# Two attention layers with feed-forwards: query conversions one stage per step, and last norms on ScalarE

**Profiler page.** How to read it: one execution, slowest core, us unless ns; L and a number is a source line. 1 busy time by engine, 2 the same in 40 slices (tenths; PEclk the granted TensorE clock), 3 DMA queues, 4 the chain that set the end, 5 groups by cost and what they waited for, 6 DMA issues and landing times.

```text
span 481.9 us, 9589 instructions
## 1 busy us (share of the span) xinstructions
PE 377.4 (78%) x3069; PEld 246.0 (51%) x3069; DVE 358.9 (74%) x1191; ACT 269.2 (56%) x542; POOL 157.9 (33%) x343
## 2 busy tenths in 40 slices
PE   2776999999997468999627789999999843982547
PEld 1543666666654247989602246666665421431147
DVE  7786999999944464574276799999999353798882
ACT  3362777767775146234211267777777822598950
POOL 2552432475441569100173326453433010000000
PEclk9996999999999559999955599999999975996959
DMA  6363444243220022164215012221110000000002
GB/s 198 102 222 108 140 123 117 81 122 110 66 64 7 11 78 60 42 224 160 66 45 142 12 36 80 80 60 52 49 49 4 3 1 1 1 0 0 0 1 87
DMA packets 53381, 33.75 MB, mean 70 GB/s; under 512 B 4924, under 2 KB 50236, under 8 KB 53332
## 3 DMA queue, kind: packets, MB, share of 16 engines
q1 hardware_dynamic: 49132, 29.51, 20.5%
q0 software_dynamic: 1024, 2.10, 1.4%
q10 hardware_dynamic: 3176, 1.54, 1.1%
HBM read 15.86 MB, written 10.09 MB: 54 GB/s over the span
## 4 chain that ended last, share of the span: by engine, by line
PE 57%; DVE 15%; issue 10%; ACT 7%; DMA 4%; POOL 3%; ACTq 2%; SPq 1%; DVEq 0%; POOLq 0%
PE ps L931 11%; PE ps L898 10%; PE ps L918 9%; PE ps L1198 4%; PE ps L1189 4%; DVE mx L820 4%; PE ps L1438 3%; PE ps L1422 3%; DMA qstack<-mt 2%; DVE am L1328 2%; PE ps L970 2%; PE ps L1017 1%; PE ps L956 1%; DVE kstack L1346 1%; PE ps L947 1%
## 5 line engine op out<-in xcount | busy, mean ns | idle before, releaser
L820 DVE TENSOR_REDUCE mx<-ps 128x2 f32<-128x512 f32 x256 | 172.6, 681 | 22.4 <-PE ps L918 22.0
L664 ACT ACTIVATE ex<-ps 128x512 f32<-128x512 f32 x256 | 137.7, 603 | 26.0 <-PE ps L898 24.3
L918 PE MATMUL ps<-kstack,qstack 122*128 122x256 bf16 x512 | 90.3, 293 | 5.7 <-DVE mx L820 4.4
L898 PE MATMUL ps<-qstack,kstack 128*128 128x256 bf16 x512 | 79.8, 277 | 9.4 <-DMA qstack<-mt 6.4
L931 PE MATMUL ps<-ex,vpad 128*32 128x256 f32 x1024 | 68.5, 385 | 0.1
L918 PEld LDWEIGHTS ps<-kstack,qstack 122*128 122x128 bf16 x512 | 46.0, 102 | 30.9 <-DVE mx L820 21.6
L898 PEld LDWEIGHTS ps<-qstack,kstack 128*128 128x128 bf16 x512 | 45.9, 99 | 28.2 <-ACT ex L664 11.5
L931 PEld LDWEIGHTS ps<-ex,vpad 128*32 128x32 f32 x1024 | 26.7, 109 | 24.8 <-issue 10.7
L604 POOL DMA_INDIRECT ctxt<-ys_d,gslot x16 | 15.7, 979 | 49.0 <-DMA ys_d<-on 45.2
L1411 PE MATMUL ps<-c,w3t 128*128 128x512 f32 x48 | 23.6, 648 | 10.3 <-ACT w L1303 10.3
L611 POOL TENSOR_SCALAR xn<-x,nw,nmr 128x128 f32<-128x128 f32 x32 | 14.2, 451 | 50.4 <-DVE nmr L773 43.1
(11 more groups left out here) (202 smaller groups left out, 648.4 us busy)
## 6 DMA issues: line engine op xcount, KB each, us to landing
qstack<-qparts SPq DMA_DIRECT2D x94, 64.0 KB, 2.3
kstack<-kd SPq DMA_DIRECT2D x30, 192.0 KB, 3.0
w<-in_L_ffn_W SPq DMA_DIRECT2D x16, 256.0 KB
kd<-c SPq DMA_DIRECT2D x6, 512.0 KB, 2.8
kd<-c SPq DMA_DIRECT2D x6, 384.0 KB, 3.7
ot<-xs_d SPq DMA_DIRECT2D x23, 64.0 KB, 1.8
ys_d<-on SPq DMA_DIRECT2D x23, 64.0 KB, 1.7
out<-x SPq DMA_DIRECT2D x4, 256.0 KB, 2.2
```

Of the source, the lines that this page charges most:

```text
L664: C.activation(ex[:, n % 4, r, :, :], st_bank[u % 3][:, :].rearrange("p (k q) -> p k q", k=2), ACT.Exp, scale=ISQ).then_inc(sm("exp_done"), 1)
L820: V.reduce_max(mx[:, n % 2, :, r, p], a_bank[u % 3][:, :].rearrange("q (t k) -> q t k", t=2), AX.X).then_inc(sm("red_done"), 1)
L898: last = T.matmul(st_bank[u % 3][:, S * t:S * t + S], kstack[:, b % RING, r, s, P * t:P * t + P], qstack[:, b % RING, s, :], start=(t == 0 ...
L918: last = T.matmul(a_bank[u % 3][:, S * t:S * t + S], qstack[0:MROW, n % RING, p, P * t:P * t + P], kstack[0:MROW, n % RING, r, p, :], star ...
```

**Starting point.**

- median of 3 executions: 482.21 us (482.04 to 483.21)
- profiled execution, time and span: 483.92 us, span 481.9 us
- TensorE busy: 377.4 us (78%)
- VectorE busy: 358.9 us (74%)
- ScalarE busy: 269.2 us (56%)
- GpSimd busy: 157.9 us (33%)

**Computes.**

```python
x = x + _L0_xattn_ref(_layernorm(x), ctx, ctx, w_out, b_out)      # 16 heads, softmax(q k / sqrt(8)) v, then w_out
x = x + _L0_ffn_ref(_layernorm(x), Wr, W1, W2)                    # top-1 of 8 experts, gelu
x = x + _L1_xattn_ref(_layernorm(x), ctx, ctx, W_Q, b_Q, W_K, b_K, W_V, b_V, W_O, b_O)
x = x + _L1_ffn_ref(_layernorm(x), w_gate, w_up, w_down)          # x is (8, 256, 128) float32

def _L1_xattn_ref(x_q, x_k, x_v, W_Q, b_Q, W_K, b_K, W_V, b_V, W_O, b_O):
    Q = (x_q @ W_Q + b_Q).reshape(B, L, H, dk).transpose(0, 2, 1, 3)
    K = (x_k @ W_K + b_K).reshape(B, S, H, dk).transpose(0, 2, 1, 3)
    V = (x_v @ W_V + b_V).reshape(B, S, H, dk).transpose(0, 2, 1, 3)
    scores = jnp.einsum('bhld,bhsd->bhls', Q, K) / jnp.sqrt(jnp.float32(dk))
    attn = jax.nn.softmax(scores, axis=-1)
    ctx = jnp.einsum('bhls,bhsd->bhld', attn, V)
    return ctx.transpose(0, 2, 1, 3).reshape(B, L, H * dk) @ W_O + b_O

def _L1_ffn_ref(x, w_gate, w_up, w_down):
    def act_qdq(x):      # one scale for the whole tensor
        scale = jnp.maximum(jnp.max(jnp.abs(x)) / qmax, 1e-12)
        return jnp.clip(jnp.round(x / scale), -qmax - 1.0, qmax) * scale
    x = act_qdq(x)
    up = act_qdq(x @ lpbq_dequant(w_up).T)
    gate = act_qdq(x @ lpbq_dequant(w_gate).T)
    gate = act_qdq(gate * fixed_qdq_u16(jax.nn.sigmoid(gate)))
    return act_qdq(gate * up) @ lpbq_dequant(w_down).T
```

**Change tried.** In layer 1 only (but for the load of Exp's table, which a one-column activation at the end of the experts stage brings forward). The conversion of batches 1 and 2 is cut into four stages (transpose; projection and first part; each of the two subtractions with its part), one in each of the steps (-2, 3) to (-2, 6) and (-1, 1) to (-1, 4). Slots 2 and 5 of batch 0's queries are issued by ScalarE instead of SyncE. The norms of batches 6 and 7 behind the attention are made by ScalarE as Identity with a scale and a bias, at steps (9, 0) and (10, 0), instead of by GpSimd. In the steps with b of 8 and more VectorE runs the 15 instructions of a norm's chain one after the other in step s = 0. The all-reduce of zeros moves from step (6, 7) to (7, 7), behind GpSimd's norm of batch 5.

```diff
@@ -472,6 +472,7 @@
...
         ACT_SLOTS = (2, 5)
+        FIRST_SLOTS = ACT_SLOTS
...
@@ -513,7 +514,7 @@
...
                             sp.wait_ge(*upto("parts_ready", L, n + 1))
-                        if L == 1 or n > 0 or i not in ACT_SLOTS:
+                        if n > 0 or i not in ACT_SLOTS:
                             query_slot(sp, n, i)
...
@@ -603,7 +604,7 @@
...
                                                  in_offset=bass.IndirectOffsetOnAxis(ap=gslot[:, t:t + 1], axis=0)).then_inc(sm("gathered", m), 16)
-                if s == 7 and ok(b - 2):
+                if s == 7 and ok(b - 2) and (L == 0 or b - 2 not in ACT_NORMS):
                     n = b - 2
...
@@ -611,7 +612,7 @@
...
                     pool.wait_ge(*upto("xn2_ready", L, n + 1))
-                if L == 1 and (b, s) == (6, 7):
+                if L == 1 and (b, s) == (7, 7):
                     link(pool, G.partition_all_reduce(col(13), zt[:, 0:1], P, bass.bass_isa.ReduceOp.max), "pool_chain")
...
@@ -624,36 +625,76 @@
...
+        ACT_NORMS = (6, 7)
+
         def query_parts_act(act, L, n):
...
             for c in range(3):
-                if c:
-                    act.wait_ge(sm("q_less"), 2 * n + c + 6 * L)
-                dst = qparts[:, n % 2, c, :]
-                if L == 0:
-                    last = C.copy(dst, misc[:, 0:S])
-                else:
-                    last = C.activation(dst, misc[:, 0:S], ACT.Identity, bias=bqk[:, 0:1])
-                if c == 0:
-                    last.then_inc(sm("q_evac"), 2)
-                elif c == 1:
-                    last.then_inc(sm("q_mid"), 1)
-                else:
-                    last.then_inc(sm("parts_ready"), 1)
-
-        def query_less_pe(pe, L, n):
-
-            for c in range(2):
-                if c == 0:
-                    pe.wait_ge(*upto("q_evac", L, 2 * n + 2))
-                else:
-                    pe.wait_ge(sm("q_mid"), n + 1 + 3 * L)
-                T.matmul(misc[:, 0:S], nidentb[:, :], qparts[:, n % 2, c, :], start=False, stop=True, skip_group_check=True).then_inc(sm("q_less"), 1)
+                query_part_act(act, L, n, c)
+
+        def query_part_act(act, L, n, c):
+            if c:
+                act.wait_ge(sm("q_less"), 2 * n + c + 6 * L)
+            dst = qparts[:, n % 2, c, :]
+            if L == 0:
+                last = C.copy(dst, misc[:, 0:S])
+            else:
+                last = C.activation(dst, misc[:, 0:S], ACT.Identity, bias=bqk[:, 0:1])
+            if c == 0:
+                last.then_inc(sm("q_evac"), 2)
+            elif c == 1:
+                last.then_inc(sm("q_mid"), 1)
+            else:
+                last.then_inc(sm("parts_ready"), 1)
+
+        def query_less_pe(pe, L, n, c):
+
+            if c == 0:
+                pe.wait_ge(*upto("q_evac", L, 2 * n + 2))
+            else:
+                pe.wait_ge(sm("q_mid"), n + 1 + 3 * L)
+            T.matmul(misc[:, 0:S], nidentb[:, :], qparts[:, n % 2, c, :], start=False, stop=True, skip_group_check=True).then_inc(sm("q_less"), 1)
+
+        SPREAD = {(1, -2, 3 + g): (1, g) for g in range(4)}
+        SPREAD.update({(1, -1, 1 + g): (2, g) for g in range(4)})
+
+        def spread_pe(pe, n, g):
+            if g == 0:
+                pe.wait_ge(*upto("xn_ready", 1, n + 1))
+                pe.wait_ge(*upto("parts_ready", 1, n))
+                for t in range(TPB):
+                    last = T.transpose(misc[:, P * t:P * t + P], xn[:, 2 * n + t, :], ident[:, :])
+                last.then_inc(sm("t_done"), 1)
+            elif g == 1:
+                pe.wait_ge(sm("xnt_evac"), n + 1)
+                T.matmul(misc[:, 0:S], wq[:, :], xnt[:, :], start=True, stop=True).then_inc(sm("qp_done"), 1)
+            else:
+                query_less_pe(pe, 1, n, g - 2)
+
+        def spread_act(act, n, g):
+            if g == 0:
+                act.wait_ge(*upto("t_done", 1, n + 1))
+                C.copy(xnt[:, :], misc[:, 0:S]).then_inc(sm("xnt_evac"), 1)
+            else:
+                if g == 1:
+                    act.wait_ge(sm("qp_done"), n + 1)
+                    if n == 2:
+                        act.wait_ge(*upto("q_loaded", 1, 16 * SLOTS, 0))
+                query_part_act(act, 1, n, g - 1)
...
             for b, s in steps:
+                if L == 1 and s == 0 and b - 3 in ACT_NORMS:
+                    n = b - 3
+                    k = (b - 1) % 2
+                    act.wait_ge(*upto("ln_step", L, LN_LEN * (b - 1 - LNB + 1)))
+                    act.wait_ge(*upto("xn2_ready", L, n))
+                    for i in range(2):
+                        t = 2 * n + i
+                        last = C.activation(xn[:, t, :], x[:, t, :], ACT.Identity, scale=nw[:, k, 1, 2 + i:3 + i], bias=nmr[:, k, 2 + i:3 + i])
+                    last.then_inc(sm("xn2_ready"), 1)
                 if ok(b):
...
@@ -662,7 +703,9 @@
...
                         C.activation(ex[:, n % 4, r, :, :], st_bank[u % 3][:, :].rearrange("p (k q) -> p k q", k=2), ACT.Exp, scale=ISQ).then_inc(sm("exp_done"), 1)
-                n = transposed_at(b, s)
+                if (L, b, s) in SPREAD:
+                    spread_act(act, *SPREAD[L, b, s])
+                n = transposed_at(b, s) if L == 0 or b in (-3, ) or b >= 0 else None
                 if n is not None:
...
@@ -675,10 +718,13 @@
...
                         C.copy(xnt[:, :], misc[:, 0:S]).then_inc(sm("xnt_evac"), 1)
-                n = queries_at(b, s)
+                n = queries_at(b, s) if b in (-3, ) or b >= 0 else None
                 if L == 1 and n is not None and n < 3:
...
                     query_parts_act(act, L, n)
+                    for i in FIRST_SLOTS:
+                        act.wait_ge(*upto("parts_ready", 1, 1))
+                        query_slot(act, 0, i)
                 elif L == 1 and n is not None:
...
@@ -818,8 +864,11 @@
...
                         V.reduce_max(mx[:, n % 2, :, r, p], a_bank[u % 3][:, :].rearrange("q (t k) -> q t k", t=2), AX.X).then_inc(sm("red_done"), 1)
-                    if ok(b + 4) or ok(b - 2):
+                    if (ok(b + 4) or ok(b - 2)) and b < B:
                         ln_dve(dve, L, b, 2 * s + r)
+                    elif ok(b - 2) and (s, r) == (0, 0):
+                        for u in range(LN_LEN):
+                            ln_dve(dve, L, b, u)
                     if (s, r) == (2, 0) and ok(b - 1):
...
@@ -982,7 +1031,11 @@
...
                     free.append(upto("mt_evac", L, n + 1))
-                n = transposed_at(b, s)
+                if (L, b, s) in SPREAD:
+                    spread_pe(pe, *SPREAD[L, b, s])
+                    if SPREAD[L, b, s][1] == 3:
+                        free.append(upto("parts_ready", 1, SPREAD[L, b, s][0] + 1))
+                n = transposed_at(b, s) if L == 0 or b in (-3, ) or b >= 0 else None
                 if n is not None:
...
@@ -994,7 +1047,8 @@
...
                     if L == 0 and n < 3:
-                        query_less_pe(pe, L, n)
+                        query_less_pe(pe, L, n, 0)
+                        query_less_pe(pe, L, n, 1)
                         free.append(upto("parts_ready", L, n + 1))
...
@@ -1101,6 +1156,7 @@
...
                         C.copy(w3t[:, FF * k:FF * k + FF], ps[k][:, 0:FF]).then_inc(sm("wt_evac"), 1)
+            C.activation(spare[:, :], bqk[:, 0:1], ACT.Exp)
...
             def dl(ins):
```

**Outcome.** Change in run time: -2.4%.

| | before | changed |
|---|---|---|
| median | 482.49 us (482.04 to 483.21, 4 runs) | 471.66 us (469.87 to 472.66, 4 runs) |
| ratio | | 0.976, 95% interval 0.9732 to 0.9788 |
| span of the profiled execution | 481.9 us | 469.6 us |

A forecast was written before the change was run, and what follows sets the result against it. Serial latency, not throughput, was taken to bound layer 1's start and drain, both on the path: 4.1 + 1.2 - 1.3 = 4.0 us plus 7.0 us, so 482.2 - 11 = 471.2 us, range 468.0 to 474.5.

The forecast's parts named there:

- the switch of GpSimd: Layer 1's drain: GpSimd's roughly 6 us change from ordinary work to the real all-reduce gets hidden, saving 5.2 us.
- the one for spreading the conversions: Layer 1's start: one stage per step lets score matmuls run in between, saving 4.1 us less 1.3 us.
- the second switch: Drain: GpSimd's change to the real all-reduce at 403.84, 5.9 us after the last norm; hiding it saves 5.2 us.
- The unbroken norm chain: Drain: batch 7's chain no longer contains batch 6's maximum and starts with the last residual add, saving 1.5 us.
- ScalarE being quicker at the two tiles: Drain: ScalarE's two norms replace 0.88 us on GpSimd, saving 0.3 us.
- projections squeezed in at half clock: Layer 1's start, where VectorE's maxima then bound: these give back about 1 us, entered as 1.3 in the sum.
- the two query slots by ScalarE: Layer 1's start: first scores wait for batch 0's query loads, 0.6 us per SyncE issue; moving two saves 1.2 us.
- batch 2's gap: Layer 1's start: whole query conversion between score matmuls, 269.00 to 273.08, starving VectorE of maxima for about 4.1 us.
- The rival, a clock kept low for longer: Full attention stage: TensorE's clock stays at half 16 us more, time near 487 us; slower given chance 0.03.

**Why the prediction was right, and which of its steps missed.**

The prediction was 471.2 us with a range of 468.0 to 474.5; the kernel took 471.66 us against 482.49 us before, ratio 0.976 (0.9732 to 0.9788). Its largest term, the switch of GpSimd, held in size, and so did, net, the one for spreading the conversions. But that the sum came within 0.5 us is in part luck: it forecast 11 us from two places that gave 9.4 us by the traces, and the change saved another 1.3 us at a third, in layer 0, for which it had no term.

**Main cause: GpSimd's switch of about 6 us left the path.** Behind the last norm GpSimd runs a partition all-reduce, and in the kernel before it started 5.90 us after that norm, with nothing that the profile shows in between. With the last two norms made by ScalarE the all-reduce starts 0.2 us after the end of the maximum that releases it, and the stretch from the last residual add to the feed-forward's scaled rows fell from 13.04 to 6.44 us. With these two norms put back on GpSimd and the warm-up all-reduce (the one over zeros) put back where it had been, that stretch was 11.48 us and the kernel took 477.16 us. So 5.0 us of the 10.8 hang on this part; the prediction had 5.2.

**The warm-up does nothing in the changed kernel.** The prediction said that the norms on ScalarE and the warm-up all-reduce behind batch 5's norm together hide the second switch. Without any warm-up the kernel took 472.41 us (ratio 0.9772, interval 0.9737 to 0.9806, over that of the changed kernel), and the all-reduce started 0.2 us behind its maximum all the same, 12.62 us after GpSimd's last norm. So the switch needs no warm-up to start it and is paid while GpSimd stands in the semaphore wait; what hides it is that GpSimd's ordinary work ends early enough. The trace of before points the same way: counted from the end of the last ordinary instruction its two all-reduces started 6.04 and 5.90 us later, although the second was released only 0.65 us into that time and so came 5.2 us behind its release. The Trainium skill, GPSIMD Engine Reference, section "Instruction dispatch", states about 6 us for the first call of a freshly loaded kernel, with no instruction of its own in the profile. The size agrees with the 5.7 to 6.0 us here, which were paid at each all-reduce that followed ordinary instructions.

**The unbroken norm chain gave 1.2 us in layer 1's drain, against 1.5 predicted.** With the chains interleaved again the stretch behind the last residual add was 7.65 us instead of 6.44. The prediction added 0.3 us for ScalarE being quicker at the two tiles; it is not: 0.88 us on either engine. Together the drain gave 6.6 us where 7.0 were forecast.

**The same edit gave 1.3 us in layer 0, which the prediction left out.** The chains became unbroken behind both layers' attention. From layer 0's last residual add to the first load of the expert stage it was 21.4 us in the kernel before and in the one with interleaved chains, and 20.1 to 20.2 us in the five with unbroken ones.

**One conversion stage per step gave about what was predicted, by two errors that cancel.** The prediction took 4.1 us of starved VectorE less 1.3 us for projections squeezed in at half clock (its text says about 1 us, its sum 1.3), 2.8 us net. VectorE in fact starved for 3.14 us; the 4.1 us is TensorE's gap, part of which VectorE bridged with scores that were ready. And spreading gave back only 0.6 us and not 1.3: of the 3.14 us, 2.56 were gained by the first Exp, and before it VectorE waits just once more, for 0.28 us. From the first maximum to the first Exp it was 19.88 us before, 17.32 us changed, and 19.86 us with the conversions alone put back in one piece. In whole times that last kernel took 476.81 us (ratio 0.9849, 0.9798 to 0.99), and its first Exp came 3.6 us later against the first norm; the other 1.0 us is batch 1's conversion ahead of the first scores, with ScalarE's load issue standing ahead of it, a collision that the kernel before did not have.

**The step that failed: the two query slots by ScalarE gave nothing, against 1.2 us predicted.** With all six slots by SyncE the first Exp came 31.37 us after the first norm, against 31.84 us with two by ScalarE. The prediction took two issues of 0.6 us off SyncE as two issues off the path. Three slots wait for the last part, slots 3 to 5; with ScalarE's help SyncE issues two behind it and ScalarE, which issues both of its slots there, two as well, so the last issue begins 0.63 us sooner and not 1.2. Then the last load takes 3.17 us to land instead of 2.36. Two things differ that may account for it: ScalarE's second issue takes 0.84 us, and SyncE's next loads of `kstack`, free to start sooner, share the DMA engines (mean busy share 0.91 between 254 and 256 us, against 0.52 between 259 and 261 us, the like time with SyncE issuing all). What each is worth was not tried. The Trainium skill, DMA: Bandwidth & Descriptors, section "Issuing engines are not separate DMA queues", states that issuing from several engines saves only the sequencer's time to issue. The traces agree: the 0.63 us is one issue's time, and nothing of it was left when the load had landed. What the start did gain beyond batch 2's gap is small: the first maximum came 14.52 us after the first norm's statistics, against 14.71 before.

**What is left open.** The stretches add up to 2.8 us at layer 1's start and 6.6 us in its drain, 9.4 us, and 1.3 us were saved in layer 0; the medians differ by 10.8 us and the interval of the ratio allows 10.2 to 12.9 us. That the 1.3 us reach the end in full is an estimate: the code behind them varied by more than that between profiles. The rival, a clock kept low for longer, did not come: the mean granted clock between 284 and 300 us was 1.00 before and after.

**What to carry to other kernels.**

If GpSimd needs a partition all-reduce at a point of the critical path, look at what its last ordinary instruction is, not at whether an all-reduce was run before: give that ordinary work to another engine so that, by the 5.7 to 6.0 us seen here, GpSimd is idle for 6 us ahead of the reduction. A serial conversion that bounces between two engines cost its consumer 0.28 us here instead of 3.14 once each of its stages stood in a step of its own between independent matmuls. Read what starves from the consumer's own idle time, not from the producer's gap. Check for every condition in an edit which other loops it reaches: here one without the layer saved 1.3 us that nobody had counted. Before a load is moved to a second issuing engine, ask what the first engine will issue in the time that it gains.

**What the runs showed of the hardware that was not expected.**

GpSimd's switch is not bound to the wait of the instruction that needs it: with the all-reduce 12.6 us after the last ordinary instruction and held by a semaphore until 0.2 us before it started, nothing of the switch was left behind the wait. The switch back costs as well, and delays work that is ready: in the kernel before the norm of batch 5 started 7.17 us after the end of the all-reduce of zeros, though VectorE had its inputs ready at 383.5 us, 3.5 us earlier.

TensorE's granted clock first rose 17 us sooner in the changed kernel. The windows of 2 us in the kernel before (us; sum; busy of PE, PEld, DVE, ACT, POOL; granted clock; DMA share; GB/s):

```profile
258.00:260.00 2.00, 2.00 (x9) 0.92 (x8) 1.28 (x3) 0.47 (x1) 0.00 (x0) 0.50 0.73 212
...
270.00:272.00 2.00, 1.38 (x3) 0.49 (x3) 0.40 (x2) 0.47 (x1) 1.16 (x5) 0.50 0.00 0
...
276.00:278.00 2.00, 1.02 (x6) 0.23 (x4) 2.00 (x8) 0.94 (x1) 0.00 (x0) 0.93 0.09 23
```

and in the changed kernel:

```profile
258.00:260.00 2.00, 1.97 (x12) 0.90 (x10) 1.72 (x7) 1.05 (x3) 0.00 (x0) 0.75 0.09 26
260.00:262.00 2.00, 1.00 (x6) 0.23 (x4) 2.00 (x7) 0.37 (x1) 0.00 (x0) 1.00 0.39 106
...
264.00:266.00 2.00, 1.88 (x9) 1.00 (x8) 2.00 (x9) 0.37 (x1) 0.87 (x5) 0.50 0.61 174
```

Before, the clock stayed at half (0.50, which is 1.2 GHz) through every window from 254 until 276 us; in the changed kernel it went to full (1.00, 2.4 GHz) at about 259 us behind 3 us of nearly unbroken matmuls, fell back to half near 262 us behind a window in which TensorE was busy for 1.00 of 2 us, and rose and fell once more before it rose for good at about 276 us. With the conversions alone put back in one piece it stayed at half until 276 us again, so the early rise goes with the spread conversions. Why is open: the kernel before had TensorE busy for 2.00 of 2 us between 258 and 260 us too, and stayed at half. The gain in time was not measured by itself, as VectorE's maxima bound that stretch.
